# Graph network and routed feed-forward on one core: own rows read in order, look-ups moved earlier, selection in 16-bit halves

## The chip, the core and the metric

The kernel runs on one core of a Trainium2 chip. The metric is the device time of one execution in microseconds (us). Five engines take part: TensorE (PE in the profile, PEld for its weight loads), VectorE (DVE), ScalarE (ACT), GpSimd (POOL) and SyncE (SP, which here only issues DMAs). Each has its own instruction stream, and they meet at semaphores.

## The reference, cut to what matters

```python
# 50000 nodes x 256, 25000 edges sorted by dst; dst = 50000 * uniform**2, so small numbers occur most
x = x + gnn(layernorm(x), src, dst)              # three layers:
#   h = x @ W; out = segment_sum(h[src] * norm, dst) + b, self loops included; gelu after 1 and 2
#   norm = deg_inv_sqrt[src] * deg_inv_sqrt[dst]
x = x + ffn(layernorm(x))                        # routed:
#   weights = x @ wr + br                        # one number per node
#   _, idx = top_k(weights, 25000); sel_idx = idx[:24999]
#   y = (gelu(x[sel] @ w1 + b1) @ w2 + b2) * weights[sel]
#   out = x with y added in the selected rows
```

So half of the nodes, those with the largest router weight, go through the feed-forward part (hidden width 1024).

## The kernel before, in words

A node's message comes from the *node values* of its source, and only nodes with an incoming edge need sums. The program has these stages:

1. **Node stage** (L395 to L855). All nodes are taken as if they had no incoming edge, in 196 pairs of 256 rows. For each pair: statistics and normalising, three layers (transpose on PE, a split of the transposed tile into a high part by ACT and a low part by DVE, 1 + 12 matmuls), the residual, the router product and the final scaling. Each engine has a list `stages` of (step, lag) pairs; in iteration i it runs each step for pair i minus lag, in the order of the list. `turning` puts 28 iterations (U) into the body of a hardware loop, `plain` writes them out. POOL raises four variances per pair to the power -1/2 (L532), and beside it issues indirect DMAs for the edges: it notes each node's last edge (L509, iterations 0 to 48), fetches the rows of x of the destinations into `xd` (L517, from iteration 49, which SP stores in edge order as `x_dst`), and asks for the degrees of sources and destinations (L525, from iteration 64).
2. **Edge stage** (L927 to L1186), three layers of 196 tiles of 128 edges. For each tile: POOL gathers the sources' rows (`msg`, ring of 4), DVE adds the carry from the tile before (L1115), PE sums by destination with the matrix `same` (L1012), DVE adds the destination's own row times a factor (L1130, from `own`), PE transposes, ACT and DVE split, PE multiplies, ACT applies gelu, SP stores. In layer 0 the own row is the normalised row: a second gather by POOL (L981); layers 1 and 2 read it in edge order through SP. DVE makes `same` in layer 0 as well (L1103). Layer 2 also makes the edges' final rows, stored in edge order by SP (L953).
3. **Selection stage** (L1281 to L1535). POOL scatters the edges' 196 final tiles to the output (L1323, loads by SP with a ring of 14). DVE meanwhile looks for the 24999th largest weight among 128 x 588 candidates (16 rounds of two bits, L1420), then for a node number that settles ties (8 rounds, L1458), then writes the chosen candidates' numbers into lists: each of 25 rounds takes the eight largest of every row and clears them (L1487, L1490). What a row has beyond 200 goes, four times eight, to `spill`, is spread over the rows (`spread`), and whatever is left after that is taken in further rounds. Each group of eight list columns is one turn of the next stage.
4. **Feed-forward stage** (L1556 to L1770). A turn takes 8 x 128 rows in two blocks k = 0, 1 of 512 rows. POOL's work in a block is `look_up` (four gathers of a row's scale, weight and number, L1575), `fetch` (four gathers of the rows, L1586) and `put` (four scatters of the results, L1593, each after its `y`). PE transposes (L1623), multiplies with w1 (48 matmuls of 512 columns) and w2 (96 of 256 columns).

Stages are separated by a barrier for all engines. The last engine there decides.

## Time and profile before

| | |
|---|---|
| time, median of 3 runs | 4234.73 us (4225.89 to 4238.72) |
| profiled execution | 4253.27 us, its span 4251.5 us |
| PE | 3506.1 us busy (82%) |
| PEld | 3175.9 us (75%) |
| POOL | 2760.2 us (65%) |
| DVE | 2733.2 us (64%) |
| ACT | 2160.2 us (51%) |
| DMA | mean 161 GB/s; 40 to 301 GB/s by slice |

The shares are means over stages with different limits, so the page alone does not say what a change in one stage is worth: the stages have to be read one by one. A busy share of PE is the time in which at least one matmul was under way by the record; a matmul's record is longer than the distance to the next one.

### The profile page before, as it was taken

How to read it: one execution, taken by the hardware profiler on the slowest of the kernel's cores; microseconds unless marked ns; L12 is line 12 of the kernel's file. 1: busy time of each engine (PE TensorE's matmuls, PEld its weight loads, DVE VectorE, ACT ScalarE, POOL GpSimd, SP SyncE). 2: the span in 40 equal slices, each digit the busy share in tenths (PEclk: the TensorE clock that was granted, in tenths of full speed). 3: DMA queues.
4: the chain of work that ended last, by engine and by line, in shares of the span. 5: the costliest groups of instructions: out<-in, count | busy, mean ns of one | idle time of the engine just before them, and what ended most of it. 6: DMA issues, size and time to landing. Idle time of an engine off the chain costs nothing. (4 is left out here: it accounts for less than half of the span.)

```text
span 4251.5 us, 90955 instructions
## 1 busy us (share of the span) xinstructions
PE 3506.1 (82%) x24452; PEld 3175.9 (75%) x24452; DVE 2733.2 (64%) x8454; ACT 2160.2 (51%) x4331; POOL 2760.2 (65%) x2804
## 2 busy tenths in 40 slices
PE   4998999999996666689989882008999999999997
PEld 4998999999995555578877771007888888888886
DVE  4888888888886556567779996654444444444443
ACT  2776777777774333334447662004444444444443
POOL 4885778778787777755557666765555555555555
PEclk9999999999998999999999996558999999999999
DMA  5987888887664666678879886541111111111110
GB/s 102 215 217 222 301 283 299 288 283 245 204 212 129 183 183 184 184 203 248 241 219 271 259 255 184 176 156 41 40 40 40 40 42 41 41 40 41 40 30 12
DMA packets 506326, 684.06 MB, mean 161 GB/s; under 512 B 100643, under 2 KB 330682, under 8 KB 505822
## 3 DMA queue, kind: packets, MB, share of 16 engines
q1 hardware_dynamic: 398834, 480.54, 36.4%
q0 software_dynamic: 102736, 199.29, 17.8%
q8 instruction: 154, 2.52, 0.3%
q14 instruction: 202, 1.65, 0.1%
q10 hardware_dynamic: 4400, 0.05, 0.1%
HBM read 328.59 MB, written 363.29 MB: 163 GB/s over the span
## 5 line engine op out<-in xcount | busy, mean ns | idle before, releaser
L390 PE MATMUL bank<-w_hi,xt_hi 128*128 128x256 f32 x2352 | 659.2, 280 | 0.0
L392 PE MATMUL bank<-w_hi,xt_lo 128*128 128x256 f32 x2352 | 658.7, 280 | 0.1
L391 PE MATMUL bank<-w_lo,xt_hi 128*128 128x256 f32 x2352 | 656.1, 279 | 0.0
L1694 ACT ACTIVATE hid<-bank,fb_col 128x512 f32<-128x512 f32 x416 | 287.4, 691 | 675.0 <-PE bank L1635 430.8
L976 POOL DMA_INDIRECT msg<-rows,got_src x392 | 401.5, 1024 | 273.8 <-PE bank L1012 234.9
L1737 DVE TENSOR_TENSOR hid_lo<-hid,hid_hi 128x512 fp32r<-128x512 f32 x416 | 282.9, 690 | 455.0 <-ACT hid_hi L1698 455.0
L1012 PE MATMUL bank<-msg,same 128*128 128x256 f32 x1176 | 383.5, 408 | 212.1 <-DVE msg L1115 174.3
L1649 PE MATMUL bank<-f_hi,hid_hi 128*128 128x256 f32 x1664 | 478.5, 288 | 54.6 <-DVE hid_lo L1737 54.6
L741 DVE TENSOR_TENSOR xt_lo<-bank,xt_hi 128x512 fp32r<-128x512 f32 x588 | 401.1, 682 | 140.0 <-ACT xt_hi L632 139.5
L1593 POOL DMA_INDIRECT out_dram<-y,put_i x208 | 255.5, 1228 | 346.2 <-DVE y L1749 313.5
L1115 DVE SCALAR_TENSOR_TENSOR msg<-bank,carry_by,msg 128x256 f32<-128x256 f32 x585 | 284.1, 486 | 303.7 <-DMA msg<-rows,src_i 188.8
L391 PEld LDWEIGHTS bank<-w_lo,xt_hi 128*128 128x128 f32 x2352 | 448.3, 191 | 31.3
L1652 PE MATMUL bank<-f_lo,hid_hi 128*128 128x256 f32 x1664 | 471.1, 283 | 0.0
L1651 PE MATMUL bank<-f_hi,hid_lo 128*128 128x256 f32 x1664 | 470.9, 283 | 0.0
L1054 ACT ACTIVATE et_hi<-bank 128x256 fp32r<-128x256 f32 x588 | 227.0, 386 | 470.6 <-PE bank L1022 470.3
L390 PEld LDWEIGHTS bank<-w_hi,xt_hi 128*128 128x128 f32 x2352 | 450.0, 191 | 0.0
L392 PEld LDWEIGHTS bank<-w_hi,xt_lo 128*128 128x128 f32 x2352 | 447.3, 190 | 0.3 <-issue 0.3
L632 ACT ACTIVATE xt_hi<-bank 128x512 fp32r<-128x512 f32 x588 | 344.7, 589 | 81.6 <-PE bank L584 79.9
L1649 PEld LDWEIGHTS bank<-f_hi,hid_hi 128*128 128x128 f32 x1664 | 317.7, 191 | 88.4 <-DVE hid_lo L1737 74.6
L1012 PEld LDWEIGHTS bank<-msg,same 128*128 128x128 f32 x1176 | 180.6, 192 | 258.9 <-issue 226.9
L1586 POOL DMA_INDIRECT ox<-out_dram,about x216 | 217.1, 1005 | 185.4 <-issue 176.8
L391 PE MATMUL bank<-w_lo,et_hi 128*128 128x256 f32 x1176 | 334.2, 284 | 0.0
(283 smaller groups left out, 10951.6 us busy)
## 6 DMA issues: line engine op xcount, KB each, us to landing
rows<-hid SPq DMA_DIRECT2D x392, 256.0 KB
rows<-n SPq DMA_DIRECT2D x196, 256.0 KB
rows<-eo SPq DMA_DIRECT2D x392, 128.0 KB
own<-rows SPq DMA_DIRECT2D x392, 128.0 KB
xin<-in_x_dram SPq DMA_DIRECT2D x195, 256.0 KB, 3.3
out_dram<-xin SPq DMA_DIRECT2D x195, 256.0 KB, 4.0
x_dst<-xd SPq DMA_DIRECT2D x98, 256.0 KB, 4.5
xe<-x_dst SPq DMA_DIRECT2D x196, 128.0 KB
```

What stands on the lines that cost most here:

```text
L390: nc.tensor.matmul(out_ps, hi(k), whi(k), start=False, stop=False, skip_group_check=True)
L391: nc.tensor.matmul(out_ps, hi(k), wlo(k), start=False, stop=False, skip_group_check=True)
L392: last = nc.tensor.matmul(out_ps, lo(k), whi(k), start=False, stop=(k == KC - 1), skip_group_check=True)
L632: nc.scalar.activation(xt_hi[:, l, v.at(2), :, :].rearrange("p k c -> p (k c)"), pT[l][:, :], ACT.Copy).then_inc(xh_done[l], 1)
L741: v_.tensor_tensor(xt_lo[:, l, v.at(2), :, :].rearrange("p k c -> p (k c)"), pT[l][:, :], xt_hi[:, l, v.at(2), :, :].rearrange("p k c -> p ...
L976: g.indirect_dma_start(out=msg[:, t % RING, :], out_offset=None, in_=rows[layer], in_offset=bass.IndirectOffsetOnAxis(ap=ids, axis=0)).the ...
L1012: t_.matmul(pS[v.at(2)][:, 0:D], same[:, v.n, :], msg[:, v.at(RING), :], start=True, stop=True).then_inc(sum_done, 1)
L1115: v_.scalar_tensor_tensor(out=msg[:, v.at(RING), :], in0=pS[(v.off - 1) % 2][:, 0:D], scalar=carry_by[:, bass.ds(v.n, 1)], in1=msg[:, v.at ...
L1649: t_.matmul(y_ps, hid_hi[:, s, rr], f2_hi[:, f, :], start=(f == 0 and r % 2 == 0), stop=False, skip_group_check=True)
L1651: t_.matmul(y_ps, hid_lo[:, s, rr], f2_hi[:, f, :], start=False, stop=False, skip_group_check=True)
L1652: last = t_.matmul(y_ps, hid_hi[:, s, rr], f2_lo[:, f, :], start=False, stop=last_f, skip_group_check=True)
L1694: nc.scalar.activation(hid[:, f % 2, :], pA[f % 2][:, :], ACT.Gelu_apprx_tanh, bias=fb1_col[:, f:f + 1]).then_inc(act_done, 1)
```

## The change

- **Node stage.** PE, ACT and DVE have their lists in another order: on PE the three transposes stand ahead of the three multiplications. DVE gets statistics of the fetched destination rows (two `bn_stats`, two `bn_aggr` in each of 98 iterations from iteration 56), kept in `mv_dst`; POOL's fetch of rows waits for them (`xs_done`).
- **Edge stage.** In layer 0 the own row is loaded by SP in edge order from `x_dst` (raw x) and normalised by ACT (`normalise_own`); POOL's second gather is gone, and POOL computes scale and shift for four tiles at a time (`power`, `shift`). `own` and `dst_row` have rings of 7; `xe` shares the space of `eo`. The loops of layers 0 and 1 have bodies of 28 tiles, not 4. In layer 2 POOL scatters every fourth tile itself (`put`), the rest is stored as before.
- **Selection stage.** POOL has 147 scatters, in a ring of 7; `ox` is cleared by POOL. The weights are mapped to integers, split in two 16-bit halves held as floats, and searched in 8 + 8 rounds by `search`, which also does the 8 rounds on numbers. The lists are filled by halves of a row (294 candidates each), 12 times eight from each half. The reciprocal that POOL waits for (after 100 scatters, `MIDDLE`) stands behind the extraction.
- **Feed-forward stage.** POOL fetches first and looks up one block further ahead, then puts. The low parts `f1_lo`, `f2_lo` are made at its start.

In the order of PE in the node stage, one iteration reads as follows before; `n` and `hid` are the three transposes' sources.

```order
L584 MATMUL bank<-ident,hid 128x128 x4
L592 MATMUL bank<-bias_mix,two_ones 128x512
```

After the change the twelve transposes of an iteration stand together:

```order
L589 MATMUL bank<-ident,n 128x128 x4
L589 MATMUL bank<-ident,hid 128x128 x8
L597 MATMUL bank<-bias_mix,two_ones 128x512
```

What moved: the two later groups of four transposes stand ahead of all multiplications.

DVE in the node stage, one iteration of the stretch with the destination rows, before (register instructions left out by taking the straight part):

```order
L748 TENSOR_TENSOR xin<-bank,xin 128x512
L741 TENSOR_TENSOR xt_lo<-bank,xt_hi 128x512
L754 BN_STATS stats<-xin 128x6 x2
L741 TENSOR_TENSOR xt_lo<-bank,xt_hi 128x512
L761 BN_STATS stats<-xin 128x6 x2
```

and after:

```order
L753 TENSOR_TENSOR xin<-bank,xin 128x512
L746 TENSOR_TENSOR xt_lo<-bank,xt_hi 128x512 x3
L759 BN_STATS stats<-xin 128x6 x2
L766 BN_STATS stats<-xin 128x6 x2
L778 BN_AGGR mv<-stats 128x2 x4
L783 TENSOR_SCALAR veps<-mv 128x4
L788 SCALAR_TENSOR_TENSOR shift_all<-mv,rs_all 128x4
L790 TENSOR_SCALAR one_rs<-rs_all 128x2
L797 SCALAR_TENSOR_TENSOR junk,dot_all<-xin,mv,wr_row 128x256 x2
L807 BN_STATS stats_dst<-xd 128x6 x2
L816 BN_AGGR mv_turn<-stats_dst 128x2 x2
```

Two statistics and two aggregates more at the end, and no other work any more between the aggregate and the instruction that reads it.

POOL in layer 0 of the edge stage, before:

```order
L976 DMA msg<-rows,src_i 128x256
L981 DMA own<-rows,dst_safe 128x256
L976 DMA msg<-rows,src_i 128x256
L981 DMA own<-rows,dst_safe 128x256
```

and after, four tiles:

```order
L1021 TENSOR_TENSOR rs_d<-veps_d,minus_half 128x4
L1016 DMA msg<-rows,src_i 128x256
L1026 TENSOR_TENSOR shift_d<-minus_d,rs_d 128x4
L1016 DMA msg<-rows,src_i 128x256 x3
```

Eight gathers for four tiles became four gathers and two small operations.

POOL in the selection stage and in the first turn of the feed-forward stage, after the change (the pieces left out are single copies):

```order
L1394 DMA out_dram<-xo,emit_i 50000x256 x100
L1419 TENSOR_TENSOR meta<-rs,rec 128x588
L1420 TENSOR_TENSOR meta<-shift,rec 128x588
L1394 DMA out_dram<-xo,emit_i 50000x256 x47
```

```order
L1645 DMA ox<-out_dram,about 128x256 x4
L1626 COPY put_i<-about 128x4
L1628 COPY ask_i<-lists_i 128x4
L1634 DMA about<-meta_dram,ask_i 128x4 x4
L1652 DMA out_dram<-y,put_i 50000x256 x4
```

The scatters are 100 + 47, with the two products between them that need the reciprocal. In a block the fetch of `ox` now stands ahead of the look-up of `about`; before, `about` stood ahead of `ox`.

The diff, cut to its core (indentation reduced):

```diff
+      at_least(pool, xs_done, k - 6)
...
-    stages = [(turn_rows(0), 3), (multiply(0), 4), (turn_rows(1), 5), (multiply(1), 6), (turn_rows(2), 7),
-         (multiply(2), 8)]
+    stages = [(turn_rows(0), 3), (turn_rows(1), 5), (turn_rows(2), 7),
+         (multiply(0), 4), (multiply(1), 6), (multiply(2), 8)]
...
-    stages = [(high(0), 3), (normalise, 2), (gelu(0), 4), (high(1), 5), (gelu(1), 6), (finish, 12), (high(2), 7)]
+    stages = [(high(0), 3), (high(1), 5), (high(2), 7), (normalise, 2), (gelu(0), 4), (finish, 12), (gelu(1), 6)]
...
-    stages = [(residual, 9), (low(0), 3), (statistics, 0), (low(1), 5), (statistics_x2, LN2), (aggregate, 0, LN2),
-         (low(2), 7), (add_eps, 0, LN2), (scales, 1, LN2), (route, LN2 + 1)]
+    def statistics_dst(k):
+
+      dve.wait_ge(XD_LD[k.at(7)], 32 * (k.turn(7) + 1))
+      for s in range(2):
+        last = v_.bn_stats(stats_dst[:, k.at(2), s, :], xd[:, k.at(7), s, :])
+      last.then_inc(xs_done, 1)
...
+      for s in range(2):
+        last = v_.bn_aggr(mv_turn[:, k.at(U), s, :], stats_dst[:, k.at(2), s, :])
+      last.then_inc(xm_done, 1)
...
+    stages = [(residual, 9), (low(0), 3), (low(1), 5), (low(2), 7), (statistics, 0), (statistics_x2, LN2),
+         (aggregate, 0, LN2), (add_eps, 0, LN2), (scales, 1, LN2), (route, LN2 + 1)]
...
-    turning(dve, HOOK, NP, stages, U)
+    more = [*stages, (statistics_dst, HOOK, PAIRS - NP), (aggregate_dst, HOOK + 1, PAIRS - NP),
+        (keep_dst, HOOK + 1, PAIRS - NP)]
+    plain(HOOK, HOOK + U, NP, more, U)
+    turning(dve, HOOK + U, HOOK + 3 * U, more, U)
+    plain(HOOK + 3 * U, HOOK + 4 * U, NP, more, U)
+    turning(dve, HOOK + 4 * U, NP, stages, U)
...
-dst_row = ring("dst_row", [P, RING, P])
+veps_d = ring("veps_d", [P, ET])
+rs_d = ring("rs_d", [P, ET])
+minus_d = ring("minus_d", [P, ET])
+shift_d = ring("shift_d", [P, ET])
+dst_row = ring("dst_row", [P, 7, P])
 msg = ring("msg", [P, RING, D])
-own = ring("own", [P, RING, D])
+own = ring("own", [P, 7, D])
...
-xe = ring("xe", [P, RING, D])
+xe = eo
...
-    plain(0, WARM4, ET, stages(layer), RING)
-    turning(eng, WARM4, ET, stages(layer), RING)
-    plain(ET, ET + last, ET, stages(layer), RING)
+    plain(0, U, ET, stages(layer), U)
+    turning(eng, U, ET, stages(layer), U)
+    plain(ET, ET + last, ET, stages(layer), U)
...
+        at_least(sp, tot_done, total(layer, v) - 6)
+        sp.dma_start(own[:, v.at(7), :], (ext3[layer] if layer else x_dst3)[v.n]).then_inc(O_LD[v.at(7)], 16)
...
+      if v.at(RING) != RING - 1:
+        sp.wait_ge(fin3_done, v.n + 1)
+        sp.dma_start(edge_out3[v.n], x2[:, v.at(U), :]).then_inc(OUT_ST[v.at(RING)], 16)
...
-      fetch_own(t)
+      if t % 4 == 2 and t // 4 + 2 < ET // 4:
+        power(t // 4 + 2)
+      if t % 4 == 3 and t // 4 + 2 < ET // 4:
+        shift(t // 4 + 2)
...
+      if t >= 24 and (t - 24) % RING == RING - 1:
+        put(t - 24)
...
+    def normalise_own(v):
+
+      alone(act, O_LD[v.at(7)], 16 * (v.turn(7) + 1))
+      alone(act, scd_done, v.turn(4) + 1)
+      nc.scalar.activation(own[:, v.at(7), :], own[:, v.at(7), :], ACT.Identity,
+                bias=shift_d[:, bass.ds(v.n, 1)], scale=rs_d[:, bass.ds(v.n, 1)]).then_inc(on_done, 1)
...
-BASE = K_SEL // (P * 8) + 1
+BASE = K_SEL // (P * 8) // 2 * 2
 SPILL = 4
 REST = -(-CAND // 8) - BASE - SPILL
-ALL = BASE + SPILL + REST + 1
...
-XO = 14
-MIDDLE = 126
+XO = 7
+STORED = [t for t in range(ET) if t % RING != RING - 1]
+MIDDLE = 100
...
+    g.memset(ox[:, :, :, :], 0.0)
...
+    link(v_.tensor_scalar(w_flag[:, :], w_int, 31, -2147483648, ALU.arith_shift_right, ALU.bitwise_or))
+    link(v_.tensor_tensor(w_map[:, :], w_int, w_flag[:, :], ALU.bitwise_xor))
+    v_.tensor_scalar(w_flag[:, :], w_map[:, :], 16, 65535, ALU.logical_shift_right, ALU.bitwise_and)
+    link(v_.tensor_scalar(w_low[:, :], w_map[:, :], 65535, None, ALU.bitwise_and))
+    v_.tensor_copy(upper[:, :], w_flag[:, :])
+    v_.tensor_scalar(lower[:, :], w_low[:, :], 1.0, None, ALU.add)
...
+      with dve.Fori(0, rounds) as b:
+        step = b * 3 + count[0]
+        for k in range(3):
+          last = v_.tensor_scalar(scratch[k], values, tried[:, k:k + 1], 0.0, compare, ALU.add,
+                      accum_out=cnt[:, k:k + 1])
+        last.then_inc(c_cnt, 1)
+        v_.tensor_scalar(ahead[:, :], digits_f_flat[:, bass.ds((b + (17 - rounds)) * 3, 3)], found[:, 0:1], None,
+                ALU.add).then_inc(c_step, 1)
+        alone(dve, c_step, step + 1)
+        alone(dve, c_tot, b + (first + 1))
+        v_.tensor_scalar(flags[:, :], bank[6][:, 0:3], target, 0.0, advance, ALU.add,
+                accum_out=digit[:, 0:1]).then_inc(c_ready, 1)
+        alone(dve, c_ready, b + (first + 1))
+        v_.scalar_tensor_tensor(out=tried[:, :], in0=digit[:, 0:1].to_broadcast([P, 3]),
+                    scalar=digits_f_flat[:, bass.ds((b + (16 - rounds)) * 3, 1)], in1=ahead[:, :],
+                    op0=ALU.mult, op1=ALU.add).then_inc(c_step, 1)
+        v_.scalar_tensor_tensor(out=found[:, :], in0=digit[:, 0:1],
+                    scalar=digits_f_flat[:, bass.ds((b + (16 - rounds)) * 3, 1)], in1=found[:, :],
+                    op0=ALU.mult, op1=ALU.add).then_inc(c_step, 1)
+        alone(dve, c_step, step + 3)
+      count[0] += 3 * rounds
...
+    plenty = (heavier[:, :], equal[:, :], keys[:, :])
+    search(found_u, 0, 0.0, upper[:, :], ALU.is_ge, ALU.is_ge, float(K_SEL), plenty, 8)
...
+    search(found_l, 8, 1.0, lower[:, :], ALU.is_ge, ALU.is_ge, float(K_SEL), plenty, 8)
...
-    with dve.Fori(0, BASE) as t:
-      v_.max(top8[:, :], keys[:, :]).then_inc(c_take, 1)
-      alone(dve, c_take, t * 2 + 1)
-      v_.tensor_copy(lists[:, bass.ds(t * 8, 8)], top8[:, :])
-      v_.match_replace(keys[:, :], top8[:, :], keys[:, :], 0.0).then_inc(c_take, 1)
-      alone(dve, c_take, t * 2 + 2)
+    HALF = CAND // 2
+    halves = (slice(0, HALF), slice(HALF, CAND))
+    for t in range(BASE // 2):
+      for h in range(2):
+        if t:
+          dve.wait_ge(c_take, t * 4 - 1 + h)
+        o = (t * 2 + h) * 8
+        v_.max(lists[:, o:o + 8], keys[:, halves[h]]).then_inc(c_take, 1)
+      for h in range(2):
+        dve.wait_ge(c_take, t * 4 + 1 + h)
+        o = (t * 2 + h) * 8
+        v_.match_replace(keys[:, halves[h]], lists[:, o:o + 8], keys[:, halves[h]], 0.0).then_inc(c_take, 1)
+    dve.wait_ge(c_take, BASE * 2)
...
-    v_.memset(ox[:, :, :, :], 0.0)
-    dve.wait_ge(f_split, 2)
-    v_.tensor_tensor(f1_lo[:, :, :], f1_in[:, :, :], f1_hi[:, :, :].bitcast(F32), ALU.subtract)
-    v_.tensor_tensor(f2_lo[:, :, :], f2_in[:, :, :], f2_hi[:, :, :].bitcast(F32), ALU.subtract)
+    dve.wait_ge(c_meta, 1)
+    v_.reciprocal(rec3[:, :, :], rec3[:, :, :]).then_inc(c_meta, 1)
+    v_.tensor_copy(meta[:, :, :, 0], w_cand[:, :, :]).then_inc(c_w, 1)
...
+    look_up(1, 0)
     def turn_body(t):
       for k in range(2):
-        look_up(t + 1, k)
         fetch(t + 1, k)
+        look_up(t + 1 + k, 1 - k)
         put(t, k)
...
+    v_.tensor_tensor(f1_lo[:, :, :], f1_in[:, :, :], f1_hi[:, :, :].bitcast(F32), ALU.subtract).then_inc(f_low, 1)
+    v_.tensor_tensor(f2_lo[:, :, :], f2_in[:, :, :], f2_hi[:, :, :].bitcast(F32), ALU.subtract).then_inc(f_low, 1)
```

## Rows read from the trace of the kernel before

**Rows 1.** Busy time by stage: us, engine busy (instructions), PEclk, DMA share, GB/s.

```profile
48.00:1345.00 1297.00, 1234.89 (x10004) 1198.62 (x10004) 1045.76 (x3779) 925.74 (x1767) 996.91 (x992) 0.98 0.79 239
1347.00:1842.00 495.00, 337.58 (x2133) 283.54 (x2133) 295.37 (x784) 150.51 (x388) 372.42 (x392) 0.98 0.68 182
...
2176.00:2587.00 411.00, 355.85 (x2156) 290.80 (x2156) 383.12 (x1567) 271.19 (x784) 265.11 (x244) 0.96 0.84 251
...
2867.00:4251.00 1384.00, 1247.46 (x7912) 1106.76 (x7912) 581.53 (x1203) 653.99 (x992) 726.20 (x745) 0.98 0.13 37
```

**Rows 2.** The same for 80 us of the node stage.

```profile
640.00:720.00 80.00, 80.00 (x663) 77.93 (x662) 67.54 (x247) 61.42 (x118) 64.64 (x66) 1.00 0.89 298
```

**Rows 3.** The residual add of each pair, by line: ns min/median/max, first, last start.

```profile
L748 DVE TENSOR_TENSOR xin<-bank,xin x13: 687/691/694, 642.3 to 716.4; 128x512 f32<-128x512 f32 x13
```

**Rows 4.** Waits, 100 to 340 us: who, for whom, us in total, times, longest.

```profile
DVE shift_all L783 <- POOL rs_all L532: 37.0, 39, 1.1
```

**Rows 5.** Add of the own row, layers 0, 1, 2: ns min/median/max, first, last start.

```profile
L1130 DVE SCALAR_TENSOR_TENSOR tot<-own,own_by,bank x196: 469/473/480, 1355.2 to 1842.2; 128x256 f32<-128x256 f32 x196
...
L1130 DVE SCALAR_TENSOR_TENSOR tot<-own,own_by,bank x196: 470/473/481, 1853.7 to 2167.6; 128x256 f32<-128x256 f32 x196
...
L1130 DVE SCALAR_TENSOR_TENSOR tot<-own,own_by,bank x196: 461/477/506, 2179.4 to 2569.8; 128x256 f32<-128x256 f32 x196
```

**Rows 6.** Timeline of POOL in layer 0: start, us, [idle before <-releaser].

```profile
1600.18 0.95 POOL L981 DMA_INDIRECT own<-rows,dst_safe  x1 [0.30 <-issue]
```

**Rows 7.** Instructions of the selection stage by line.

```profile
L1422 DVE TENSOR_TENSOR cand<-best,digits x16: 161/163/236, 2596.4 to 2692.2; 128x3 int32<-128x3 int32 x16
...
L1461 DVE TENSOR_SCALAR upto_cand<-digits_f,upto x8: 202/228/257, 2706.1 to 2742.4; 128x3 f32 x8
...
L1487 DVE MAX8 top<-keys x25: 773/774/776, 2749.9 to 2812.6; 128x8 f32<-128x588 f32 x25
...
L1522 DVE MAX8 lists<-spread x4: 195/195/195, 2834.7 to 2836.3; 128x8 f32<-128x32 f32 x4
...
L1494 DVE MATCH_REPLACE8 keys<-spill,keys x4: 753/754/755, 2815.8 to 2820.8; 128x588 f32<-128x588 f32 x4
...
L1456 DVE RECIPROCAL rec<-rec x1: 3829/3829/3829, 2702.3 to 2702.3; 128x588 f32<-128x588 f32 x1
...
L1323 POOL DMA_INDIRECT out_dram<-xo,emit_i x196: 970/975/4090, 2598.6 to 2855.4; - x196
```

**Rows 8.** Timeline, POOL beside DVE's subtractions, and the next stage's start.

```profile
2823.24 4.09 POOL L1323 DMA_INDIRECT out_dram<-xo,emit_i  x1 [0.30 <-issue]
...
2827.63 1.90 POOL L1323 DMA_INDIRECT out_dram<-xo,emit_i  x1 [0.30 <-issue]
...
2866.20 0.19 POOL L1569 COPY ask_i<-lists_i 128x4 int32<-128x4 int32 x1 [9.80 <-SPq L1556]
```

**Rows 9.** Transposes of the feed-forward stage by line, early stretch, whole stage.

```profile
L1623 PE MATMUL bank<-ident,nx x32: 270/272/273, 2899.1 to 2970.2; 128*128 128x128 f32 x32
...
L1623 PE MATMUL bank<-ident,nx x424: 270/273/474, 2882.0 to 4216.9; 128*128 128x128 f32 x142
```

**Rows 10.** Waits, 3200 to 3960 us.

```profile
DVE nx L1722 <- DMA ox<-out_dram,about: 169.0, 29, 7.3
```

**Rows 11.** Timeline of DVE in one iteration of the node stage.

```profile
950.27 0.75 DVE L754 BATCH_NORM_STATS2 stats<-xin 128x6 f32<-128x256 f32 x2
...
952.42 0.38 DVE L773 BATCH_NORM_AGGREGATE mv<-stats 128x2 f32<-128x6 f32 x4
```

**Rows 12.** Timeline of DVE in a round on numbers.

```profile
2709.95 0.16 DVE L1471 SCALAR_TENSOR_TENSOR upto_cand<-upto_cand,short 128x3 f32<-128x3 f32 x1 [0.16 <-DVE short L1469]
2710.26 0.16 DVE L1474 TENSOR_REDUCE upto_part<-upto_cand 128x1 f32<-128x3 f32 x1
```

**Rows 13.** The power on POOL by line, 440 to 1300 us.

```profile
L532 POOL TENSOR_TENSOR rs_all<-veps,minus_half x136: 1035/1122/1352, 444.2 to 1298.0; 128x4 f32<-128x4 f32 x136
```

**Rows 14.** Waits in layer 2, 2200 to 2560 us.

```profile
DVE msg L1115 <- issue: 8.2, 4, 2.5
```

236 lines of the change are left out of this document (111 added, 125 removed).

## The prediction

> **What bounds the kernel now.** I read the busy time by stage first [rows 1], since the whole-kernel shares mix six stages, and then, stage by stage, the wait that ends last. In the node stage (1297 us) PE is without a gap: 80.00 of 80 us busy at full clock in a plain stretch [rows 2]. A pair takes 6.17 us there, by its residual [rows 3]. POOL is nearly as full: DVE waits for its power of -1/2 in the first 49 iterations, 39 times in 240 us [rows 4], where POOL's five operations take the whole period. In layer 0 of the edge stage a tile takes (1842.2 - 1355.2) / 195 = 2.50 us; in layer 1 it takes 313.9 / 195 = 1.61, in layer 2 390.4 / 195 = 2.00 [rows 5]. The 2.50 are two gathers on POOL at 0.95 + 0.30 us [rows 6]: POOL is the bound. Layer 1 has one gather and the same work on PE. Layer 2 goes by DVE, 383 of 411 us busy [rows 1]. The selection stage ends with POOL, not with DVE: the last of 196 scatters begins at 2855.4 and the next stage's first instruction on POOL at 2866.20 [rows 7, 8]. The feed-forward stage looks bound by PE (1247 of 1384 us) but is not quite. Four blocks after the first take 23.4 us each ((2970.2 - 0.8 - 2899.1) / 3 = 23.4, 0.8 being the start of the eighth transpose after the first). Over all 52 intervals it is (4216.9 - 0.8 - 2882.0) / 52 = 25.7, and DVE waits 169 us for the fetched rows in a stretch of 29 blocks [rows 9, 10]. So a late fetch costs 2.4 us a block.
>
> **The number of turns.** This decides a large term and stands in no row: it follows from the reference's inputs and the rules of the lists. I placed the 24999 selected nodes in the 128 rows of 588 candidates as the code does (nodes with an incoming edge through the edge that ends their run). A row holds 169 to 223 of them, 195.3 on average. Before, 25 x 8 = 200 are taken from each row, 371 are left in all, the fullest row has 7 after spreading, and there are 25 + 1 = 26 turns, which are the 52 blocks of the trace. After, 96 are taken from each half of a row. But dst is the square of a uniform number, so the first half of a row has many nodes without a place of their own: it holds 81.7 on average, the second 113.6. Then 2260 are left, up to 23 in a row after spreading (3 turns), and a row with over 32 left adds 1. That makes 24 + 3 + 1 = 28 turns, or 56 blocks.
>
> **The change, part by part**, against the profiled execution (span 4251.5, time 4253.3).
>
> *Node stage, order.* Grouping the transposes removes switches between forms of matmul. At most it can win what separates PE's 6.17 from POOL's work, which is under 0.1 us in a pair: 0 to -15 us over 196 pairs, and POOL, which is just as full, takes most of it back. I take -2.
>
> *Node stage, statistics.* 98 iterations get two `bn_stats` (0.75 us as a pair, 0.67 from the start of one to that of the next instruction) and two `bn_aggr` (half of 0.38) [rows 11]. DVE has 67.54 of 80 us, 5.2 in a pair [rows 2]; with these it is 6.07. In the new order the aggregate follows the second statistics and the variance the aggregate at once, so two waits for DVE's own results (0.16 each by a row of small operations that follow each other [rows 12]) come uncovered: 6.3 against 6.17. PE's cover is gone, and DVE binds by about 0.13. Bounds: nothing if the waits overlap, +0.35 if POOL, DVE and ACT queue up. 98 x 0.13 = +13 us (0 to +35). POOL's fetch now waits for statistics that end after its power: about 0.6 us once, which only moves POOL back within its period. Behind it wait the look-ups of degrees, needed by nobody before the stage ends. Node stage together: +11.
>
> *Layer 0.* POOL's work per tile falls to 1.25 + (1.1 for the power [rows 13] + 0.2 for the product) / 4 = 1.6 us; for the product the nearest row is a copy of its size, 0.19 [rows 8], and the power's 1.1 is the other bound (1.8 us). PE and DVE have what layer 1 has plus `same`, so 1.61 is the floor: 316 us. The other end is DMA: 0.68 of 495 us, 1.72 us per tile [rows 1], for the same bytes, since the own row is still read, only by another queue. Layer 2 gets along with a share of 0.84, so 1.72 / 0.9 = 1.91 is the slow end: 374. I take 1.80, nearer to DMA, since gathers, row loads, own loads and stores now share one period: 353 us. ACT's extra operation finds room: ACT has 150 of 495 us. The own row is loaded seven tiles ahead, so nothing waits for it. Loops with bodies of 28 cost something: in layer 2, with such bodies, DVE stands up to 2.5 us for its own next instructions, 4 times in all [rows 14]. Layers 0 and 1 now have six such places each, at 2 us (0.5 to 3): +12 in layer 0. 365 against 490: -125 (-155 to -90).
>
> *Layer 1.* The same loops: +12, less what small bodies cost now: +8 (0 to +18). *Layer 2:* POOL gets one scatter per four tiles, 4 x 1.25 + 1.25 + 1.1 = 7.35 of 8.0 us; DVE hides it. 0. But the last scatter waits for the last tile, then lands, then POOL drains before the barrier. At the selection stage's end that takes 2866.2 - 2855.4 = 10.8 us from the last scatter's start [rows 7, 8]. Today SP's stores end some 3 us after the last tile: +8 (0 to +9).
>
> *Selection stage.* On DVE, a round on the weights takes (2692.2 - 2596.4) / 15 = 6.39 us, a round on numbers (2742.4 - 2706.1) / 7 = 5.18 [rows 7]; its small operations follow each other at 0.31 [rows 12]. The new round has one of these less ahead of the compares and two less behind, and one accumulator read and one operation in the shadow more (0.15): 5.18 - 0.93 + 0.15 = 4.4. All 24 rounds then take 106 us instead of 144. The integer mapping adds 3, the joints between searches 2. The extraction takes 2812.6 - 2749.9 and one round more, 65 us. For half a row I interpolate `max` between 0.195 for 32 and 0.774 for 588 candidates, which gives 0.47; replacing, 0.754 for a row, comes to 0.45 by the same slope, and 0.08 for its load [rows 7]. Two of each, back to back, less the overlap: 1.9 us, times 12 = 23. So the reciprocal (3.83) ends at about 2747 in today's time. POOL starts its scatters at 2600.5 (2 us later for `ox`), has 100 done at 2728.5 (1.28 each), waits 18 for the reciprocal, multiplies 3, has 47 more: last start 2809, end 2820 instead of 2866. -46 (-60 to -33; the near end if DVE's rounds take 5.0).
>
> *Feed-forward stage.* The look-up leaves the path from put to fetched row, so fetch and landing come a whole look-up and its landing earlier, over 7 us, against the 2.4 that are missing. Then PE binds: 17.1 for the first interval and 55 x 23.44 = 1306, against 1334 now: -28. If the turns were as before it would be -122. The two subtractions for `f1_lo`, `f2_lo` now stand beside POOL's first look-up. The row: a scatter beside them took 4.09 us, the next 1.90, against 0.975 [rows 7, 8], 4.0 us too much, and it begins while the clearing of `ox` still runs. So +3.5 (0 to +4.4).
>
> By the Trainium skill (SBUF — State Buffer, section "Who interferes with whom") an operation of VectorE with two inputs in SBUF gets in the way of GpSimd's reads only, not of the making of descriptors. By that rule the look-ups would go unhindered and only the small copy ahead of them wait, for at most one subtraction: the term would be 0 to +2.2. The trace contradicts it where both subtractions run.
>
> *Sum:* 11 - 125 + 8 + 8 - 46 - 28 + 3.5 = -168.5. Profiled span 4083, time 4085. The profiled execution lies 18.5 us above the median of the runs, so the median is forecast as 4234.7 - 168.5 = 4066.
>
> **Rivals.**
> - *The turns stay at 26.* For it: I left rounding aside. Against: the same count gives today's 52 blocks, and 23 and 7 are far from the steps at 16 and 0. 4066 - 4 x 23.44 = 3972.
> - *The feed-forward stage stays with POOL.* For it: `put` now stands behind a fetch and a look-up, and the loop may be bound by another part of POOL's chain. Against: POOL is busy 726 of 1384 us [rows 1], and it waited for `y`. 56 blocks at 25.8: 4066 + 132 = 4198.
> - *Layer 0 does not leave its period* because DMA is already the limit there: 2.3 us a tile, 4066 + 98 = 4164. Against: a share of only 0.68.
> - *Slower than before: the clock.* Once PE has no waits in the feed-forward stage, its clock is cut. The place is these 56 blocks, the price 23.44 / clock. With the granted clock at 0.88 a block takes 26.7 us, and 56 x 3.25 = 182 us bring the time to 4248. Against: PE without a gap has a clock of 1.00 in [rows 2].
>
> **How the numbers follow.** The forecast's case has 0.84, the turns 0.03, POOL in the feed-forward stage 0.05, layer 0 0.05, the clock 0.03. Within its case the terms' ends, added as independent, make about 45 us each way; a little more above, where two rivals lie. Range 4005 to 4125. A difference of 0.3% (12.7 us) is what this measurement can tell: faster 0.95, same 0.02, slower 0.03.
>
> **What would show it.** Period of `xin` (residual) 6.3 in iterations 56 to 153 and 6.15 elsewhere; the add of the own row at 1.8 to 1.9 us in layer 0 and 1.65 in layer 1; rounds of 4.4 us; POOL idle for some 18 us ahead of its two products; 57 groups of eight transposes at 23.4 us, with no wait of DVE for `ox`. Wrong would be: 52 or 54 blocks, DVE waiting for `ox` still, a layer 0 above 390 us, a node stage more than 35 us longer.

## The result and the profile after

| | before | after |
|---|---|---|
| median of 4 runs | 4234.02 us (4225.89 to 4238.72) | 4123.86 us (4122.65 to 4130.79) |
| ratio of after to before | | 0.9745, 95% interval 0.9727 to 0.9764 |
| profiled execution, span | 4251.5 us | 4121.2 us |

The change gives 2.6%, 110 us between the medians and 130 between the profiled spans. The forecast was 4066 with a range up to 4125. By the ratio the time is 0.9745 x 4234 = 4126, so the gain was forecast too large. The 110 and the 130 differ because the profiled execution of before lay 18.5 us above its median, and that of the changed kernel 0.9 us below. Where the gain went is read from one mark per stage in each trace: the last residual, the first and last add of the own row in each layer, the first instruction of the selection stage on POOL (`bits`), the first copy of the feed-forward stage, the end.

| stretch | before | after | difference | forecast |
|---|---|---|---|---|
| to the last residual of the node stage | 1330.6 | 1359.2 | +28.6 | +11 |
| from there to the first add of layer 0 | 24.6 | 23.7 | -0.9 | 0 |
| layer 0, first to last add | 487.0 | 410.7 | -76.3 | -125 |
| layer 1 and both joints | 337.2 | 335.5 | -1.7 | +8 |
| layer 2, first to last add | 390.4 | 391.9 | +1.5 | 0 |
| tail of the edge stage | 18.0 | 26.4 | +8.4 | +8 |
| selection stage | 278.4 | 224.5 | -53.9 | -46 |
| feed-forward stage to the end | 1385.3 | 1349.2 | -36.1 | -24.5 |
| sum | | | -130.4 | -168.5 |

Between the profiled spans the forecast misses by 38 us: layer 0 (49 us) and the node stage (17 us) against some 28 us of smaller misses the other way. Between the medians it misses by 58 us (4066 against 4124). The other 20 are not in the table.

They come mostly from the trace of before itself. The kernel before with one unused tile of memory (below, under "Where the tiles lie") has the same feed-forward stage. In its trace that stage takes 1366.6 us instead of 1385.3, and its transposes span 1316.2 us instead of the 1334.9 of [rows 9]:

```profile
L1624 PE MATMUL bank<-ident,nx x424: 270/273/477, 2898.1 to 4214.3; 128*128 128x128 f32 x142
```

So in two traces the feed-forward stage of before, bound by late fetches, differs by about 19 us, and the profiled execution that the forecast was worked out from is the slow one. Of the 36.1 us in the table's last row, 17.4 stand against this second trace.

The adds of the own row after the change, by line, as in [rows 5]: 2.106, 1.592 and 2.010 us a tile for layers 0, 1, 2 (last less first start, over 195).

```profile
L1201 DVE SCALAR_TENSOR_TENSOR tot<-own,own_by,bank x196: 461/471/482, 1382.9 to 1793.6; 128x256 f32<-128x256 f32 x196
...
L1201 DVE SCALAR_TENSOR_TENSOR tot<-own,own_by,bank x196: 469/472/484, 1805.3 to 2115.9; 128x256 f32<-128x256 f32 x196
...
L1201 DVE SCALAR_TENSOR_TENSOR tot<-own,own_by,bank x196: 459/466/482, 2129.1 to 2521.0; 128x256 f32<-128x256 f32 x196
```

Layer 0's waits from 1400 to 1780 us: who, for whom, us in total, times, longest.

```profile
POOL msg L1016 <- PE bank L1074: 140.5, 151, 3.0
DVE same L1174 <- DMA dst_row<-turned_dst: 108.6, 110, 3.0
...
SPq L983 <- ACT eo L1124: 74.2, 93, 2.6
```

POOL, the bound before [rows 6], now waits 140 us for PE's sums to free a buffer. What ends last is a wait that the trace of before hardly had: DVE waits 108.6 us for `dst_row`, the row of destinations that `same` is made of. And SyncE, which issues those loads, waits 74 us for a result that it has to store. Before, from 1380 to 1830 us, the same wait of DVE was:

```profile
DVE same L1103 <- DMA dst_row<-turned_dst: 6.1, 8, 1.6
```

The residual by line, as in [rows 3], from 280 to 360 and from 640 to 720 us:

```profile
L753 DVE TENSOR_TENSOR xin<-bank,xin x12: 690/691/692, 284.9 to 353.8; 128x512 f32<-128x512 f32 x12
...
L753 DVE TENSOR_TENSOR xin<-bank,xin x12: 647/654/660, 643.2 to 715.2; 128x512 f32<-128x512 f32 x12
```

A pair takes (353.8 - 284.9) / 11 = 6.26 us where nothing was added to DVE, and (715.2 - 643.2) / 11 = 6.55 in the looped part with the statistics. Before it was 6.17 in both. The windows that answer to [rows 2] and [rows 1] (node stage, feed-forward):

```profile
640.00:720.00 80.00, 79.52 (x632) 76.28 (x631) 75.76 (x284) 57.36 (x111) 61.02 (x62) 1.00 0.87 281
...
2772.00:4121.00 1349.00, 1316.16 (x8520) 1197.16 (x8520) 644.76 (x1297) 703.13 (x1068) 732.12 (x808) 0.99 0.14 38
```

DVE has gone from 67.54 to 75.76 of 80 us. In the feed-forward stage PE is 98% busy, against 90% before, at a granted clock of 0.99.

The selection stage and the start of the next, by line and by timeline:

```profile
L1504 DVE SCALAR_TENSOR_TENSOR tried<-digit,digits_f,ahead x24: 220/222/223, 2563.5 to 2670.7; 128x3 f32<-128x3 f32 x24
...
L1394 POOL DMA_INDIRECT out_dram<-xo,emit_i x147: 967/972/1564, 2558.3 to 2765.8; - x147
...
2703.79 1.63 POOL L1419 TENSOR_TENSOR meta<-rs,rec 128x588 f32<-128x588 f32 x1 [17.16 <-DVE rec L1556]
...
2772.02 0.19 POOL L1628 COPY ask_i<-lists_i 128x4 int32<-128x4 int32 x1 [5.29 <-SPq L1615]
...
2772.74 2.50 POOL L1634 DMA_INDIRECT about<-meta_dram,ask_i  x1 [0.53 <-POOL ask_i L1628]
2775.54 1.85 POOL L1634 DMA_INDIRECT about<-meta_dram,ask_i  x1 [0.30 <-issue]
2777.70 0.95 POOL L1634 DMA_INDIRECT about<-meta_dram,ask_i  x1 [0.30 <-issue]
```

DVE's two subtractions run from 2772.04 to 2776.55: the first two look-ups lie beside them, the third does not. The transposes of the feed-forward stage, as in [rows 9]:

```profile
L1684 PE MATMUL bank<-ident,nx x456: 270/272/476, 2790.2 to 4095.9; 128*128 128x128 f32 x152
```

456 / 8 = 57 groups, so 56 blocks, at (4095.9 - 0.8 - 2790.2) / 56 = 23.3 us.

### The profile page after: what moved, and what is told of

Read it like the earlier page. It is cut to its first block and busy times, and to the rows that moved or that the text cites. A ratio compares the mean times of both kernels' runs of the same rounds, so it can differ in the third digit from the quotient of the medians.

```text
span 4121.2 us, 91700 instructions
## 1 busy us (share of the span) xinstructions
PE 3582.2 (87%) x25060; PEld 3279.3 (80%) x25060; DVE 2857.9 (69%) x8880; ACT 2300.4 (56%) x4603; POOL 2639.5 (64%) x2769
## 5 line engine op out<-in xcount | busy, mean ns | idle before, releaser
L1799 DVE TENSOR_TENSOR hid_lo<-hid,hid_hi 128x512 fp32r<-128x512 f32 x448 | 309.7, 691 | 629.7 <-ACT hid_hi L1760 629.7
L1710 PE MATMUL bank<-f_hi,hid_hi 128*128 128x256 f32 x1792 | 509.6, 284 | 0.0
L1713 PE MATMUL bank<-f_lo,hid_hi 128*128 128x256 f32 x1792 | 507.1, 283 | 0.0
L1712 PE MATMUL bank<-f_hi,hid_lo 128*128 128x256 f32 x1792 | 506.9, 283 | 0.0
L1652 POOL DMA_INDIRECT out_dram<-y,put_i x224 | 222.8, 994 | 415.8 <-DVE y L1811 365.2
L637 ACT ACTIVATE xt_hi<-bank 128x512 fp32r<-128x512 f32 x588 | 310.5, 599 | 280.7 <-PE bank L589 280.4
L746 DVE TENSOR_TENSOR xt_lo<-bank,xt_hi 128x512 fp32r<-128x512 f32 x588 | 369.2, 681 | 45.9 <-ACT xt_hi L637 42.4
L1116 ACT ACTIVATE et_hi<-bank 128x256 fp32r<-128x256 f32 x588 | 224.5, 382 | 299.3 <-PE bank L1084 298.1
L1694 PE MATMUL bank<-fx_hi,f_hi 128*128 128x512 f32 x896 | 355.1, 396 | 2.6 <-DVE wq L1794 2.6
L1695 PE MATMUL bank<-fx_hi,f_lo 128*128 128x512 f32 x896 | 354.5, 396 | 0.0
L1712 PEld LDWEIGHTS bank<-f_hi,hid_lo 128*128 128x128 f32 x1792 | 342.4, 191 | 15.2
```

Of the source, the lines that this page charges most:

```text
L637: nc.scalar.activation(xt_hi[:, l, v.at(2), :, :].rearrange("p k c -> p (k c)"), pT[l][:, :], ACT.Copy).then_inc(xh_done[l], 1)
L746: v_.tensor_tensor(xt_lo[:, l, v.at(2), :, :].rearrange("p k c -> p (k c)"), pT[l][:, :], xt_hi[:, l, v.at(2), :, :].rearrange("p k c -> p ...
L1694: t_.matmul(pA[f % 2][:, :], f1_hi[:, i, u], fx_hi[:, k, i, :], start=(i == 0), stop=False)
L1695: t_.matmul(pA[f % 2][:, :], f1_lo[:, i, u], fx_hi[:, k, i, :], start=False, stop=False)
L1710: t_.matmul(y_ps, hid_hi[:, s, rr], f2_hi[:, f, :], start=(f == 0 and r % 2 == 0), stop=False, skip_group_check=True)
L1712: t_.matmul(y_ps, hid_lo[:, s, rr], f2_hi[:, f, :], start=False, stop=False, skip_group_check=True)
```

## Experiments

Each kernel is a variant of the changed one unless said otherwise. Ratios are to the kernel before, timed beside each variant on the same chip. The profile of one and the same node stage differs by up to 13 us in its last residual (1359.2 in the changed kernel, 1372.3 in the one with the later store), as early waits for DMA fall differently: from 60 to 280 us ACT waits for earlier stores 22 us in the one and 31 in the other, and not at all in the trace of before. So the node stage is judged by its period, and single stages by their own marks.

### Layer 0: the store eight tiles behind

```diff
-  stages = [..., (load_own(layer), 0), (store_tile(layer), 6)]
+  stages = [..., (load_own(layer), 0), (store_tile(layer), 6 if layer else 8)]
```

> The changed kernel with the store of layer 0 eight tiles behind instead of six in SyncE's list. Theory A (order in SyncE's queue): in layer 0 the load of a row of dst_row stands behind a store that waits for the result of a tile six back, so it is issued only one or two tiles ahead, while it takes 4.3 us from issue to use; DVE waits 108 us for it. Two more tiles of lead take that wait away, and the tile takes 1.65 to 1.75 us instead of 2.11: layer 0 shorter by 70 to 90 us, time 4035 to 4055. Theory B (DMA is the limit: 0.74 of the 16 engines' time, 1.56 us per tile): the landing takes longer as the lead grows, the tile stays at 1.9 to 2.1 us, time 4085 to 4124.

Measured: 4072.1 us, ratio 0.9599 (0.9574 to 0.9624), 1.5% below the changed kernel's ratio. Layer 0 takes (1742.9 - 1395.8) / 195 = 1.78 us a tile. Its waits of DVE and its window, both from 1410 to 1730 us, and the same window of the changed kernel ahead of them:

```profile
1410.00:1730.00 320.00, 251.75 (x1676) 217.90 (x1674) 224.96 (x609) 191.71 (x458) 195.27 (x228) 0.99 0.76 219
```

```profile
L1201 DVE SCALAR_TENSOR_TENSOR tot<-own,own_by,bank x196: 468/473/483, 1395.8 to 1742.9; 128x256 f32<-128x256 f32 x196
...
DVE msg L1186 <- DMA msg<-rows,src_i: 40.9, 54, 2.2
...
DVE same L1174 <- DMA dst_row<-turned_dst: 1.0, 1, 1.0
...
1410.00:1730.00 320.00, 290.96 (x1989) 254.19 (x1988) 268.60 (x723) 219.94 (x542) 231.20 (x271) 0.99 0.88 260
```

The wait for `dst_row` is gone (90.7 us in this window before the edit, 1.0 now), and the gather is what comes last. The reason stands in SyncE's stream of the changed kernel:

```profile
1499.78 0.35 SPq L983 DMA_DIRECT2D rows<-eo  x1
...
1500.32 0.33 SPq L971 DMA_DIRECT2D dst_row<-turned_dst  x1
...
1500.85 0.33 SPq L977 DMA_DIRECT2D own<-x_dst  x1
...
1504.69 0.45 DVE L1174 TENSOR_SCALAR same<-dst_row,turned,norm 128x128 f32 x1 [0.91 <-DMA dst_row<-turned_dst]
```

The row issued at 1500.32 is the one that DVE takes at 1504.69, 4.4 us later, after a wait. It could not be issued earlier, because the store ahead of it in the queue waits for the gelu of a tile seven back from the row's own (six back from the loads of the same iteration). I matched all 196 loads with their uses: 83 rows were issued one tile ahead and 107 two tiles ahead, though the ring has seven places; where DVE waited, the median from issue to use was 4.32 us. With the store eight tiles behind, 151 rows are issued three tiles ahead, and SyncE's wait for that gelu falls from 61.8 to 11.8 us in the window. Theory A holds. Theory B's time, 1.9 us a tile or more, is missed. Whether DMA is the next limit, with a share of 0.88 at 1.78 us, this run does not tell.

### The node stage: lists, loops and places

Only PE's list in its old order:

> The changed kernel with only PE's list of the node stage in the order of before (a group of transposes ahead of each multiplication); ACT's and DVE's lists stay. Theory A (address): steps between matmuls stay at 117.8 ns, and the pair gets no shorter, 6.27 to 6.30 us: time 4124 to 4130. Theory B (order): steps return to 114.4 and the pair to 6.17: about 4105.

Measured: 4182.4 us, ratio 0.9862 (0.9841 to 0.9883), 1.2% above the changed kernel's ratio. Neither theory had this. The steps between matmuls stay at 117.8 ns, but a pair takes (353.3 - 280.2) / 11 = 6.65 us. PE's old order meets the new order of ACT and DVE: by the starts of PE's records the three steps from a multiplication to the next transposes take 0.545 us in an iteration instead of 0.359 in the kernel before, and the three from transposes to the bias matmul 0.247 instead of 0.084.

```profile
L753 DVE TENSOR_TENSOR xin<-bank,xin x12: 682/683/689, 280.2 to 353.3; 128x512 f32<-128x512 f32 x12
```

DVE's stretch with statistics written out:

```diff
-  plain(HOOK, HOOK + U, NP, more, U)
-  turning(dve, HOOK + U, HOOK + 3 * U, more, U)
-  plain(HOOK + 3 * U, HOOK + 4 * U, NP, more, U)
+  plain(HOOK, HOOK + 4 * U, NP, more, U)
```

> The changed kernel with DVE's iterations 84 to 139 of the node stage written out too, so that no hardware loop of DVE holds statistics of destination rows. Theory A (the loop's register work makes DVE the bound there): its pairs fall from 6.53 to 6.27 us, which is PE's period, and two loop boundaries go: 56 x 0.26 = 14.5 us and 6 to 10 us for the boundaries, time 4100 to 4105. Theory B (the statistics themselves bind, and the written-out part is only quicker because POOL has less to do there): 6.4 us or more stay, time 4115 or more.

Measured: 4124.8 us, ratio 0.9728 (0.9703 to 0.9753). The period falls as theory A says, from 6.55 to (719.8 - 644.6) / 12 = 6.27 us:

```profile
L753 DVE TENSOR_TENSOR xin<-bank,xin x13: 650/654/657, 644.6 to 719.8; 128x512 f32<-128x512 f32 x13
```

but the time does not move by what that is worth (14.5 us). The last residual comes only 6.5 us earlier: pair 28 is already 7 us later than in the changed kernel (279.4 against 272.4), the boundaries cost 3.5 us more than theirs, and layer 2 is 5 us longer. So the step of the period is shown, its worth in the whole is not.

All three lists in the old order, loops and statistics kept:

> The changed kernel with all three lists of the node stage (PE, ACT, DVE) in the order of before; DVE's statistics of destination rows stay at the end of its list. PE's list alone in the old order gave 6.65 us a pair, with waits of PE around the multiplications. Theory A' (place): steps stay at 117.8 ns; a pair takes 6.17 + 0.12 = 6.29 us or a little more, time about 4120 to 4130. Theory C (order): steps return to 114.4, a pair takes 6.17, time about 4105.

Measured: 4117.5 us, ratio 0.9698 (0.9673 to 0.9723). A pair takes (357.3 - 282.4) / 12 = 6.24 us, and (719.8 - 645.2) / 12 = 6.22 in the looped part with the statistics:

```profile
L753 DVE TENSOR_TENSOR xin<-bank,xin x13: 682/685/690, 282.4 to 357.3; 128x512 f32<-128x512 f32 x13
...
L753 DVE TENSOR_TENSOR xin<-bank,xin x13: 652/657/664, 645.2 to 719.8; 128x512 f32<-128x512 f32 x13
...
640.00:720.00 80.00, 80.00 (x656) 78.40 (x655) 76.81 (x298) 60.91 (x116) 64.05 (x64) 1.00 0.89 294
```

So the statistics as such cost nothing here: DVE's work fits in 76.81 of 80 us and PE stays without a gap. The 0.3 us a pair come from the new order of the lists together with the loop, since taking away either removes them. The two orders differ by another 0.03 us a pair in PE's own steps. The steps between matmuls stay at 117.2 ns, so the third piece of the loss, 0.07 us a pair in every iteration, is not the order.

### Where the tiles lie

The change puts a new tile (`mv_dst`, 1568 bytes per partition) ahead of the tiles of the node stage. Steps between matmuls are worked out from the starts of PE's records in iterations without a missing record; there are 33 in an iteration that lead from one matmul of 256 columns to the next. First a gap of 32 bytes, right ahead of `xt_hi`, which moves `xt_hi`, `xt_lo` and what is placed behind them:

```diff
+  pad_xt = ring("pad_xt", [P, 8])
   xt_hi = ring("xt_hi", [P, 3, 2, 4, P], F32R)
```

> The changed kernel with a gap of 32 bytes per partition ahead of xt_hi and xt_lo, so that both stand at the address modulo 64 (32) that they had before the change and that w_hi and w_lo have. Nothing else moves. Theory A (address): in the node stage a matmul starts 117.8 ns after the one before it, against 114.4 before the change, because the stationary tile lies in another phase of 64 bytes than the moving one. Then the steps return to about 114.4, a pair of the plain part takes 6.15 instead of 6.27 us, and the time falls by about 20 us (less where DVE binds, iterations 77 to 132): 4104. Theory B (order of PE's list): steps stay at 117.8, time 4124.

Measured: 4133.4 us, ratio 0.9749 (0.9729 to 0.9769). The pair stays at (357.8 - 282.2) / 12 = 6.30 us. Both theories fell: the same place modulo 64 bytes does not bring the old steps back, and with the old lists (above) the slow steps stay too. Then the kernel *before*, with an unused tile:

```diff
   wr_row = held("wr_row", [P, D])
+  pad_held = held("pad_held", [P, 392])
```

> The kernel before, with an unused tile of 1568 bytes per partition where the change put mv_dst: all tiles that come after it, xt_hi and xt_lo among them, stand at exactly the changed kernel's addresses in the node stage; order and work are those of before. The run with the gap of 32 bytes did not bring the steps back, but it left the tiles 1600 bytes away from where they were. Theory A' (place in SBUF, by more than the phase of 64 bytes): steps between matmuls rise from 114.4 to about 117.8 ns in the node stage, 0.11 to 0.13 us a pair, time +20 to +25 us, 4258 or so. Theory C (order of ACT's and DVE's work beside PE): steps stay at 114.4 and the time at 4235.

Measured: 4256.5 us, ratio 1.0030 (1.0016 to 1.0044): slower, with no instruction added. A pair takes (354.7 - 279.8) / 12 = 6.24 us.

```profile
L749 DVE TENSOR_TENSOR xin<-bank,xin x13: 681/684/689, 279.8 to 354.7; 128x512 f32<-128x512 f32 x13
...
301.41 0.28 PE L391 MATMUL bank<-w_hi,xt_hi 128*128 128x256 f32 x1
...
302.70 0.28 PE L393 MATMUL bank<-w_hi,xt_lo 128*128 128x256 f32 x1
```

These two are the first and the twelfth matmul of a group: eleven steps in 1.29 us, 117 ns each. In the kernel before they take 1.25 us, 114 ns each:

```profile
300.22 0.28 PE L390 MATMUL bank<-w_hi,xt_hi 128*128 128x256 f32 x1
...
301.47 0.28 PE L392 MATMUL bank<-w_hi,xt_lo 128*128 128x256 f32 x1
```

33 steps by 2.8 ns are 0.092 us, the three steps from a bias matmul to the next give 0.03 back, and 0.067 x 190 pairs are 13 us, which is the 0.3%. So a tile that nobody uses costs 13 us of the node stage, and the changed kernel pays it too.

Which distance matters was asked of the combined kernels that follow, all with the old lists. In each the tiles stand that far from their place before the change; `xt_lo` moves with `xt_hi` (the 117.6 ns of the expectations was a mean over a window with both kinds of step; whole iterations give 117.2):

| distance of xt_hi | of the others | pair, 280 to 360 us | steps |
|---|---|---|---|
| 0 (before) | 0 | 6.17 | 114.4 ns |
| 1568 | 1568 | 6.24 | 117.2 |
| 1664 | 1568 | 6.25 | 117.5 |
| 2048 | 1568 | 6.23 | 116.9 |
| 1664 | 1664 | 6.27 | 117.9 |
| 1792 | 1792 | 6.17 | 114.4 |
| 2048 | 2048 | 6.17 | 114.4 |

With all tiles at the same place modulo 256 bytes the old period is back; modulo 128 is not enough, and moving `xt_hi` and `xt_lo` without the others is not either. Which other tile takes part is open: the sources of the transposes and `xin` are the largest that moved. That it repeats at 256 rests on 1792 and 2048 alone.

### Turns, products, and the combined kernels

The first combination: later store, DVE written out, and in the selection stage

```diff
-  HALF = CAND // 2
+  HALF = 336
...
-  MIDDLE = 100
+  MIDDLE = 113
```

> The changed kernel with four edits in different stages, each to be read in its own stage: store of layer 0 eight tiles behind (measured alone: layer 0 at 1.78 us a tile); DVE's statistics stretch written out (node stage 6 us shorter when alone); the row of candidates split at column 336 instead of 294, so that both parts hold 97.6 chosen ones on average; the two products of the selection stage after 113 scatters instead of 100. By my count from the inputs the split leaves 1036 instead of 2260 chosen ones over, at most 13 in a row after spreading and none beyond: 2 further turns instead of 3 + 1, so 26 turns, 52 blocks, 53 groups of transposes and 4 x 23.4 = 94 us less. The products after 113 scatters: POOL stood 17.2 us for the reciprocal, which 13 more scatters at 1.28 fill: -16.6 us. Sum against the changed kernel: -64 - 6 - 94 - 17 = -181, time 3943 (3925 to 3965). Rival for the turns (the number follows the total left, not the halves): 56 blocks stay and the time is 4037. Rival for the products (DVE or SyncE ends the stage instead): 10 us or more of the 17 stay.

Measured: 3952.7 us, ratio 0.9315 (0.9291 to 0.934); profiled span 3943.8.

```profile
L1682 PE MATMUL bank<-ident,nx x424: 270/272/473, 2704.0 to 3916.6; 128*128 128x128 f32 x142
...
2633.75 1.63 POOL L1417 TENSOR_TENSOR meta<-rs,rec 128x588 f32<-128x588 f32 x1 [2.40 <-DVE rec L1554]
```

424 / 8 = 53 groups, 52 blocks, at (3916.6 - 0.8 - 2704.0) / 52 = 23.3 us. The count of turns follows from the halves, not from the total, and both rivals fall: POOL's stand ahead of its products went from 17.16 to 2.40 us, and the selection stage from 224.5 to 209.9.

The second combination takes the old lists in place of the written-out stretch, and the gap ahead of `xt_hi` is 96 bytes, so that `xt_hi` stands 1664 bytes from its old place:

> The changed kernel with the node stage's three lists as before, the store of layer 0 eight tiles behind, the split at column 336, the products after 113 scatters, and a gap of 96 bytes ahead of xt_hi alone: xt_hi and xt_lo then stand 1664 bytes from where they were before the change, which is the same place modulo 128. The unused tile in the kernel before raised the steps between matmuls from 114.4 to 117.6 ns, so the place decides; the gap of 32 bytes (1600 away, same place modulo 64) did not help. Theory A1 (the place modulo 128 decides): steps 114.4, a pair 6.17 instead of 6.24 us, node stage 13 us shorter than with the lists alone, time 3932. Theory A2 (a longer distance, or another tile's place, decides): steps 117.6, a pair 6.24, time 3945. The rest as in the last combination: 52 blocks, layer 0 at 1.77 us a tile.

Measured: 3939.8 us, ratio 0.9258 (0.9238 to 0.9277). The pair stays at 6.25 us (table above).

The third moves `xt_hi` by 2048 bytes, and gives the gathered rows a ring of seven and the own rows one of four:

```diff
-  msg = ring("msg", [P, RING, D])
-  own = ring("own", [P, 7, D])
+  msg = ring("msg", [P, 7, D])
+  own = ring("own", [P, RING, D])
```

> As the last kernel, but the gap ahead of xt_hi is 480 bytes, so that xt_hi and xt_lo stand 2048 bytes from where they were; and in the edge stage the gathered rows have a ring of seven tiles instead of four (POOL may run six tiles ahead of PE's sums), the own rows one of four. Place: if the place modulo 2048 (or 256, 512, 1024) decides, steps return to 114.4 and a pair to 6.17; if they stay at 117.6, it is not xt's place that matters but another tile's. Edge stage: with the store eight tiles behind, DVE in layer 0 waits 41 us for the gather in 320 us and the DMA share is 0.88. Theory D (the gather's lead binds): layer 0 goes from 1.77 to 1.60 to 1.65 us a tile, -25 us. Theory E (DMA binds): it stays at 1.75 or more. Layer 1 stays at 1.59 (its own rows have a shorter lead: up to 1.65). Layer 2 is DVE's: 2.00, at most 0.02 less.

Measured: 4020.0 us, ratio 0.9449 (0.9432 to 0.9467), 80 us worse than the second.

```profile
L1203 DVE SCALAR_TENSOR_TENSOR tot<-own,own_by,bank x196: 461/471/483, 1373.5 to 1816.5; 128x256 f32<-128x256 f32 x196
...
L1203 DVE SCALAR_TENSOR_TENSOR tot<-own,own_by,bank x196: 470/472/482, 1827.8 to 2120.5; 128x256 f32<-128x256 f32 x196
...
DVE same L1176 <- DMA dst_row<-turned_dst: 101.0, 85, 2.9
...
SPq L979 <- DVE tot L1203: 78.5, 79, 2.5
```

Layer 0 went to 2.27 us a tile, by the same mechanism from another side: SyncE now stands at the load of the own row until its slot is free, and the row of destinations behind it is late again (101 us in 290). Layer 1, which has no such row, went from 1.58 to (2120.5 - 1827.8) / 195 = 1.50 us, 16 us in all. In the changed kernel (1806 to 2115 us) DVE waited 28.8 us for gathered rows there; now that wait is gone and PE is busy throughout:

```profile
DVE msg L1186 <- DMA msg<-rows,got_src: 28.8, 32, 2.1
```

```profile
1828.00:2120.00 292.00, 291.58 (x2129) 269.35 (x2130) 235.03 (x583) 148.04 (x386) 181.24 (x192) 0.99 0.89 260
```

So part of layer 1's period was the lead of its gathers, and I had not seen that either.

The fourth keeps seven places for both (the rows of destinations lie in space that only layer 2 uses) and moves all tiles by 2048 bytes:

```diff
   mv_dst = held("mv_dst", [P, ET, 2])
+  pad_held = held("pad_held", [P, 120])
...
-  dst_row = ring("dst_row", [P, 7, P])
+  dst_row = x2[:, 0:7, 0:P]
```

> Node stage: lists as before, and mv_dst is followed by an unused tile of 480 bytes, so that every tile that came after it, not xt_hi alone, stands exactly 2048 bytes from its place before the change. Edge stage: store of layer 0 eight tiles behind, own rows and dst_row with rings of seven (dst_row in space that layer 2 uses later), gathered rows with a ring of seven. Selection: split at 336, products after 113 scatters. Place: if the places of all tiles modulo 2048 or less decide, the steps between matmuls are 114.4 ns and a pair takes 6.17 us; if they are 117 ns still (6.23 to 6.25 us a pair), the absolute place decides. Edge stage: the last run lost layer 0 (2.27 us) because its own rows had a ring of four, so that SyncE stood for DVE ahead of the rows; with seven that is gone. Layer 1 keeps 1.50 (PE's own work). Layer 0, theory D (the gather's lead): 1.60 to 1.66; theory E (DMA at a share of 0.88 to 0.9): 1.72 to 1.78. Time: 3940 - 15.6 for layer 1 - 0 to 30 for layer 0 - 0 to 15 for the node stage = 3880 to 3925.

Measured: 3899.2 us, ratio 0.9204 (0.9185 to 0.9223).

```profile
L754 DVE TENSOR_TENSOR xin<-bank,xin x13: 681/684/690, 280.9 to 355.0; 128x512 f32<-128x512 f32 x13
...
302.28 0.28 PE L395 MATMUL bank<-w_hi,xt_hi 128*128 128x256 f32 x1
...
303.54 0.28 PE L397 MATMUL bank<-w_hi,xt_lo 128*128 128x256 f32 x1
...
L1203 DVE SCALAR_TENSOR_TENSOR tot<-own,own_by,bank x196: 464/479/484, 1361.7 to 1700.1; 128x256 f32<-128x256 f32 x196
...
1410.00:1660.00 250.00, 231.53 (x1570) 202.41 (x1569) 212.43 (x571) 172.54 (x428) 185.28 (x217) 0.99 0.89 264
```

The pair is back at 6.17 us, eleven steps take 1.26 us instead of 1.29, and the statistics are still in it. Layer 1 keeps 1.50. Layer 0 takes (1700.1 - 1361.7) / 195 = 1.735 us at a DMA share of 0.89. That is the time that theory E gave, and a deeper ring for the gathers, theory D, gave only 0.04 us. But theory E is not shown by it, for there is a third candidate that I had not named: SyncE itself. From 1410 to 1660 us its waits, and two rows of destinations that follow each other in its stream, are:

```profile
SPq L985 <- ACT eo L1126: 0.6, 1, 0.6
```

```profile
1512.79 0.33 SPq L973 DMA_DIRECT2D x<-turned_dst  x1
...
1514.40 0.33 SPq L973 DMA_DIRECT2D x<-turned_dst  x1
```

SyncE hardly waits for a result any more. It issues the three transfers of a tile one behind the other, 0.53 us apart in the median, and 3 x 0.53 = 1.6 of the 1.735 us are its own issuing. What ends last in this window are waits for transfers that SyncE issues: DVE 25.9 us for rows of destinations, ACT 23.5 us for earlier stores. Whether DMA or SyncE's issuing sets the 1.735 is open; a run with one of the three on another engine's queue would tell, and there is none here.

The last two change the distance and layer 0's store:

> The last kernel with two sizes changed. Node stage: all tiles stand 1664 bytes from their place before the change (the same modulo 128) instead of 2048. If 128 bytes or less is the period that matters, a pair takes 6.17 us as with 2048; if not, 6.24 as with 1568. Layer 0: its store seven tiles behind instead of eight. ACT waited 24 us for earlier stores of eo there and DVE 26 us for dst_row. If the queue's order still costs something, seven gives fewer waits for stores and more for rows; I expect 1.72 to 1.85 us a tile against 1.735. Time: 3899 if the period is 128, 3912 if it is longer, plus 0 to 20 for layer 0.

Measured: 3926.9 us, ratio 0.9264 (0.9249 to 0.928). The pair takes (359.4 - 284.2) / 12 = 6.27 us. Layer 0 takes 1.784 us a tile with the store seven tiles behind, against 1.735 with eight.

```profile
L754 DVE TENSOR_TENSOR xin<-bank,xin x13: 681/684/687, 284.2 to 359.4; 128x512 f32<-128x512 f32 x13
```

> The same with 1792 bytes (the same place modulo 256) and the store of layer 0 nine tiles behind. If the period is 256, a pair takes 6.17 us; if 512 or more, 6.24. Layer 0: more lead for the rows, less for the stores of a ring of four: 1.70 to 1.80 us a tile. Time 3899 or 3912.

Measured: 3900.6 us, ratio 0.9202 (0.918 to 0.9224), the same as the fourth.

```profile
L754 DVE TENSOR_TENSOR xin<-bank,xin x13: 683/684/691, 282.2 to 356.3; 128x512 f32<-128x512 f32 x13
...
L1203 DVE SCALAR_TENSOR_TENSOR tot<-own,own_by,bank x196: 461/480/483, 1355.4 to 1693.1; 128x256 f32<-128x256 f32 x196
...
ACT eo L1126 <- DMA rows<-eo: 49.3, 56, 1.9
```

The pair is (356.3 - 282.2) / 12 = 6.17. In layer 0, at 1.732, the waits have only changed hands: the rows of destinations are in time and ACT waits 49 us in 260 for earlier stores of `eo`, whose ring has four places. Here too SyncE issues without waiting for results (0.2 us in 250), so this run does not part the two candidates either.

The fourth and the sixth combination beat the change by 5.5% and the kernel before by 8%.

## Why the prediction was too low

- **Layer 0 (forecast -125, measured -76).** This is the step that failed: 2.106 us a tile instead of 1.80, and 410.7 us in all, past the 390 that the prediction itself named as wrong. It weighed POOL, PE, DVE and the DMA engines, and gave no term to the wait for the row of destinations, 108.6 us in 380. "The own row is loaded seven tiles ahead, so nothing waits for it" takes the depth of a ring for the lead. For the own row it came true: no wait for its load shows from 1400 to 1780 us. But the row of destinations stands in the same queue, and nobody asked how early it comes. SyncE issues in order, and the old store that waits for a gelu stands between the loads. With the store later the layer takes 1.78 us, which agrees with the forecast's 1.80; that DMA sets it, as the forecast had it, is not shown, so the agreement may be luck. The third DMA that the change puts into each iteration of SyncE is not what makes the lead short: counted in tiles it was as short before (by matching loads with uses, 106 of 196 rows one tile ahead and 85 two); [rows 5] and [rows 6] hide it, because POOL held the period at 2.50 us and two tiles of lead were 5 us. At 1.8 us they are 3.6, less than the 4.3 that the load takes. The period settled where two tiles last about as long as one load: 2 x 2.1 = 4.2. This could have been worked out from the trace of before: its list of DMA issues has 4.0 us from issue to landing, in the median, for these loads.
- **From the profile to the median.** The last line of the sum took 168.5 us, worked out against the profiled execution, from a median that lies 18.5 us lower. That supposes that the changed kernel's profile lies as far above its median; it lies 0.9 below. Where the change removes what made the profiled execution slow (the late fetches, 19 us in the feed-forward stage), the difference has to be taken from the profile alone: 4085 for this sum, not 4066. By this step 20 of the 58 us were missed.
- **Node stage (forecast +11, measured +28.6).** The sum was made of -2 for the order and +13 for the statistics. Measured, in the pair: 0.07 us for the place of the tiles, in all pairs (13 us); 0.03 us for the new order (about 5 us; the forecast had its sign wrong); 0.3 us for statistics, new order and loop together, in the 54 pairs of the looped part (15 us). The rest, about -4, is within what waits for DMA make of one profile. The forecast named the mechanism of the third (waits for DVE's own results come uncovered when the aggregate follows the statistics) and spread 0.13 over 98 pairs; it was 0.3 in the looped 54 and nothing in the others. Its own terms add to more than it took: 6.07 and two waits of 0.16 are 6.39, not 6.3, which is 0.22 a pair over PE's 6.17, or about 21 us. The mark that I gave, 6.15 us elsewhere, was missed: 6.26. The place was in no term and no rival.
- **Layer 1 (forecast +8, measured -1.7).** The long loop bodies cost nothing visible: 1.592 us a tile, and the kernel before with the unused tile has 1.594 with its bodies of four.
- **Layer 2 and the tail.** 0 and +8 stand against +1.5 and +8.4. Right in mechanism and size.
- **Selection (forecast -46, measured -53.9).** A round takes (2670.7 - 2563.5) / 23 = 4.66 with the joints between searches, and 4.41 within one; forecast 4.4. POOL stood 17.16 us; forecast 18. The extraction took 19.3 us instead of 23 (1.6 a round, as the two halves overlap more), and the drain after the last scatter 6.3 us (2765.8 to 2772.0) instead of the 10.8 of before.
- **Turns.** 28, as counted from the inputs: 56 blocks. The rival at 26 did not come, and the split at 336 turns that count into 26.
- **Feed-forward (forecast -24.5, measured -36.1).** The mechanism is right: PE binds, at 23.3 us a block against 23.44, and DVE waits for `ox` only in the first. The first interval and the other 55 take 1305 us; forecast 1306. The look-up beside the subtractions costs 2.5 + 1.85 - 2 x 0.95 = 2.45 us; forecast 3.5. What was not forecast is the end: from the last transposes to the end it is 25.3 us instead of 34.6. The size owes something to the trace that it is measured against: a late fetch cost 2.4 us a block there and (4214.3 - 0.8 - 2898.1) / 52 - 23.4 = 1.9 in the second trace of this stage.
- **The clock.** The rival with a cut clock did not come: 0.99 in the feed-forward stage, with PE 98% busy.

By the rule weighed in the prediction (the Trainium skill, SBUF — State Buffer, section "Who interferes with whom", an inference there), the making of a look-up's descriptors should go unhindered beside a subtraction with two inputs in SBUF. The rows at 2772.74 and 2775.54 take 2.50 and 1.85 us against 0.95, so here too the trace speaks against it. A look-up also reads its row numbers from SBUF, and which of its parts is held up no run here shows. The same section says that PE never waits on anyone. The steps of 114.4 and 117.2 ns with the same instructions and lists, in the kernel before with and without an unused tile, show that PE's rate at least depends on where tiles lie; whether it is then waiting for another reader or writer no run here shows.

## What to carry to other kernels

A ring's depth is not its lead: follow the issuing engine's list to the last wait ahead of the load, count the tiles between issue and use, and compare that times the *new* period with the load's time from issue to use. Add up what the issuing engine needs for its own list too. When a stage gets faster, every lead in it shrinks in us, and the next bound may be a transfer that was never waited for. After adding a tile of memory, compare PE's steps in a stage that should not have changed; a few hundred bytes of padding may be worth more than a reordered list. And take a forecast difference from the execution that it was worked out against: one trace of a stage that stands in waits for DMA can lie 19 us from the next.

## What was not expected of the hardware

- The place of tiles in SBUF changes the rate of matmuls by 2.5%: 117.2 ns from start to start against 114.4, for 128 x 128 by 256 columns in fp32r at a granted clock of 1.00, with identical instructions. Moving all tiles of the stage by 1568 or 1664 bytes gave the slow rate, by 1792 or 2048 the fast one.
- Two list orders that each keep PE full (6.24 and 6.26 us a pair) give 6.65 when PE has the one and ACT and DVE the other.
- A direct load of 64 KB to 128 partitions took 4.3 us from issue to use, where its user waited for it, at a DMA share of 0.76, in a queue with two transfers of 128 KB per tile beside it.
- SyncE's direct DMAs start 0.53 us apart when nothing holds them up, so three per tile take 1.6 us of a period.
